# Attention, spline MLP and convolution block on one core: order of SyncE's queue, spline tap transfers, and the place of the joint convolution product

## The edit

SyncE's queue carries row maxima, then swaps, before the inverses. The basis is loaded tap by tap, one tap a step, when the tap's product has been made; the finished rows go out in three transfers (steps 0, 2 and 4 of the next batch), from two buffers in turn. VectorE makes the rotary product right behind the row maximum. Turning and splitting of k and q are put elsewhere in steps 1 and 2, the normalisation one step later. The joint product is made at steps 1 and 2 in the bank U and copied out by ScalarE at steps 2 and 3; its operands are loaded during startup, one of them into the upper half of X.

```diff
@@ TensorE
+            def join_conv(m):
+                if m == 0:
+                    pe.wait_ge(conv_loaded, 32)
+                    pe.wait_ge(rope_mul, LEAD)
+                    pe.wait_ge(qnope_done, LEAD)
+                else:
+                    pe.wait_ge(u_copied, 1)
+                for k in range(4):
+                    last = pe.matmul(U, lhsT=winx_s[:, k, m * P:(m + 1) * P], rhs=wconv_s[:, k, :],
+                                     start=k == 0, stop=k == 3)
+                last.then_inc(cw_joined, 1)
...
             def step(n):
-                if s == 2 and 1 <= b < NB - 1:
-                    turn_k(t, 1)
-                if s == 3 and 1 <= b < NB - 1:
-                    turn_q(t, 1)
...
+                if s == 2 and 1 <= b < NB - 1:
+                    turn_q(t, 1)
                 if n % 2 == 0 and 0 <= n // 2 - 1 < GROUPS:
                     values(n // 2 - 1)
...
+                if 1 <= n <= 2:
+                    join_conv(n - 1)
...
+                if s == 1 and 1 <= b < NB - 1:
+                    turn_k(t, 1)
                 if s == 5 and b + 2 < NB:
                     latents(t, 2, 0)
-                if s == 7 and b + 2 < NB:
+                if s == 6 and b + 2 < NB:
                     latents(t, 2, 1)
...
-                    if k == 0 and least == NCH - 1 and j == 4:
-                        join_conv()
@@ ScalarE
-                act.dma_start(basis_s[:].rearrange("p m c -> p (m c)"), basis[b]).then_inc(basis_loaded, 16)
...
+            def load_tap(b, m):
+                act.wait_ge(tap_mul, (b - 1) * TAPS + m + 1)
+                act.dma_start(basis_s[:, m, :], basis[b][:, m * HID:(m + 1) * HID]).then_inc(basis_loaded[m], 16)
+                if m == TAPS - 1:
+                    act.dma_start(ctrl_s[:], ctrl[b]).then_inc(ctrl_loaded, 16)
...
-                act.dma_start(Wn[:, :, b, :], rows_s[:]).then_inc(rows_kept, 16)
+                if b > 0:
+                    act.wait_ge(rows_kept[w], 16 * b)
+                act.dma_start(Wn[:, w, b, :], rows_s[:, b % 2, w, :]).then_inc(rows_kept[w], 16)
+
+            def load_conv():
+                act.dma_start(wconv_s, w_conv).then_inc(conv_loaded, 16)
+                act.dma_start(winx_s[:], w_inx).then_inc(conv_loaded, 16)
+
+            def conv_keep(m):
+                act.wait_ge(cw_joined, m + 1)
+                copy(Cx_raw[:, m, :], U).then_inc(conv_kept, 1)
...
             def step(n):
+                if 2 <= n <= 3:
+                    conv_keep(n - 2)
...
-                if s == 0 and b >= 1 and n < LAST:
-                    rows(b - 1)
-                if s == 3 and 1 <= b < NB - 1:
-                    split_q(t, 1)
+                if s in (0, 2, 4) and b >= 1 and n < LAST:
+                    rows(b - 1, s // 2)
+                if b + 1 < NB and s >= 2:
+                    load_tap(b + 1, s - 2)
...
-                if s == 7 and n + 1 < LAST:
-                    load_taps(b + 1)
...
             x_norm(t0, 1)
+            load_conv()
             q_nope(t0, 0, Q)
@@ VectorE
                 if n + 1 < LAST:
                     maxima(n + 1)
...
+                if n + LEAD < LAST:
+                    rope(t, s + LEAD)
...
-                if n + LEAD < LAST:
-                    rope(t, s + LEAD)
-                if n + 2 < LAST:
-                    q_rest(n + 2)
...
+                if n % 2 == 1 and 0 <= (n - 3) // 2 < GROUPS - 1:
+                    inverse((n - 3) // 2)
@@ GpSimd
-                if n % 2 == 0 and 0 <= (n - 4) // 2 < GROUPS - 1:
-                    normalise((n - 4) // 2)
+                if n % 2 == 1 and 0 <= (n - 5) // 2 < GROUPS - 1:
+                    normalise((n - 5) // 2)
@@ SyncE
             for n in range(LAST + 4):
-                if n % 2 == 0 and 0 <= (n - 4) // 2 < GROUPS:
-                    inverses_spread((n - 4) // 2)
                 if n + 1 < LAST:
                     max_rows(n + 1)
                 if n == 0:
                     swap(3)
+                if n + LEAD < LAST:
+                    swap(n + LEAD)
+                if n % 2 == 0 and 0 <= (n - 4) // 2 < GROUPS:
+                    inverses_spread((n - 4) // 2)
                 if n % 2 == 1 and 0 <= (n - 3) // 2 < GROUPS:
                     inverses_out((n - 3) // 2)
-                if n + LEAD < LAST:
-                    swap(n + LEAD)
```

More of the change, by code:

```diff
@@ L114, in build @@
         mvare, mrstd = one(top, "mvare", [P, CT]), one(top, "mrstd", [P, CT])
+        Cx_raw = one(top, "Cx_raw", [P, KT, CONV])
+        winx_s = one(top, "winx_s", [P, 4, HID])
+        wconv_s = X[:, NTILE // 2 * HID:].rearrange("p (k c) -> p k c", k=4)
         early = ExitStack()
@@ L145, in build @@
         ctrl_s = one(attn, "ctrl_s", [P, 3, TAPS])
-        rows_s = one(attn, "rows_s", [P, 3, HID])
+        rows_s = one(attn, "rows_s", [P, 2, 3, HID])
         sprod = one(attn, "sprod", [P, 3, HID])
@@ L180, in build @@
         H = pair(top, "H", [P, 4, CHUNK])
-        wconv_s = one(top, "wconv_s", [P, 4, CONV])
-        winx_s = one(top, "winx_s", [P, 4, HID])
         winz_s = one(top, "winz_s", [P, KT, CONV])
@@ L231, in build @@
         x_added = sem("x_added")
-        basis_loaded, rows_kept = sem("basis_loaded"), sem("rows_kept")
+        first_basis, ctrl_loaded, rows_kept = sem("first_basis"), sem("ctrl_loaded"), [sem(f"rows_kept_{w}") for w in range(3)]
+        basis_loaded = [sem(f"basis_loaded_{m}") for m in range(TAPS)]
         tap_mul, tap_add = sem("tap_mul"), sem("tap_add")
@@ L237, in build @@
         cw_loaded, cw_joined, cw_hi, cw_lo = sem("cw_loaded"), sem("cw_joined"), sem("cw_hi"), sem("cw_lo")
+        conv_loaded, conv_kept = sem("conv_loaded"), sem("conv_kept")
         gate_full, up_full, down_done = sem("gate_full"), sem("up_full"), sem("down_done")
@@ L362, in turn_q @@
                 if bank is U:
-                    pe.wait_ge(u_copied, 1)
+                    pe.wait_ge(conv_kept, 2)
                 for i in range(TT):
@@ L419, in values @@
                 pe.wait_ge(exp_done, 4 * m + 4)
+                if m < 2:
+                    pe.wait_ge(conv_kept, m + 1)
                 if m > 0:
@@ L447, in turn_unit @@
                 w, r = UNITS[u]
-                pe.wait_ge(rows_kept, 16 * (2 * r + 2))
+                pe.wait_ge(rows_kept[w], 16 * (2 * r + 2))
                 if u == 1:
@@ L690, in tap_products @@
             def tap_products(t, m):
+                if t.b == 0:
+                    act.wait_ge(first_basis, 16)
+                else:
+                    t.need(act, basis_loaded[m], 16, 0)
                 if m == 0:
-                    t.need(act, basis_loaded, 32, 32)
-                    t.need(act, rows_kept, 16, 0)
+                    t.need(act, ctrl_loaded, 16, 16)
+                    if t.b >= 2:
+                        for w in range(3):
+                            act.wait_ge(rows_kept[w], 16 * (t.b - 1))
                 if m >= 2:
@@ L697, in tap_products, with load_taps, rows @@
                 for w in range(3):
-                    last = copy((rows_s if m == 0 else sprod)[:, w, :], basis_s[:, m, :], scale=ctrl_s[:, w, m:m + 1])
+                    last = copy((rows_s[:, t.b % 2] if m == 0 else sprod)[:, w, :], basis_s[:, m, :], scale=ctrl_s[:, w, m:m + 1])
                 last.then_inc(tap_mul, 1)
-            def load_taps(b):
-                if b > 0:
-                    act.wait_ge(tap_mul, b * TAPS)
-                act.dma_start(basis_s[:].rearrange("p m c -> p (m c)"), basis[b]).then_inc(basis_loaded, 16)
-                act.dma_start(ctrl_s[:], ctrl[b]).then_inc(basis_loaded, 16)
-            def rows(b):
-                if b == 0:
+            def load_taps():
+                act.dma_start(basis_s[:].rearrange("p m c -> p (m c)"), basis[0]).then_inc(first_basis, 16)
+                act.dma_start(ctrl_s[:], ctrl[0]).then_inc(ctrl_loaded, 16)
+            def load_tap(b, m):
[3 more added lines that the diff above has]
+                    act.dma_start(ctrl_s[:], ctrl[b]).then_inc(ctrl_loaded, 16)
+            def rows(b, w):
+                if b == 0 and w == 0:
                     act.wait_ge(bo_kept, PAIRS // 2)
                 act.wait_ge(tap_add, (b + 1) * (TAPS - 1))
-                act.dma_start(Wn[:, :, b, :], rows_s[:]).then_inc(rows_kept, 16)
+                if b > 0:
[7 more added lines that the diff above has]
+                copy(Cx_raw[:, m, :], U).then_inc(conv_kept, 1)
             def next_x(b):
                 tiles = slice(b * TT, (b + 1) * TT)
+                if b >= NB // 2:
+                    act.wait_ge(cw_joined, KT)
                 act.dma_start(X[:, :].rearrange("p (t d) -> p t d", d=HID)[:, tiles, :],
@@ L781, in step @@
                     exps(n, 1)
+                if s == 2 and 1 <= b < NB - 1:
+                    split_q(t, 1)
                 if n % 2 == 0 and 0 <= n // 2 - 1 < GROUPS:
@@ L794, in step @@
                 if n == LAST - 1:
```

(44 more changed lines are left out.)

## What the kernel has to compute

```python
x = x + attn(layernorm(x))    # 8 batches x 256 rows x 256; 16 heads, q latent 192, kv latent 64, rotary 64
x = x + ffn(layernorm(x))     # inter = silu(h @ gate.T) * (h @ up.T); inter @ down.T, inner width 1024
x = x + mixer(layernorm(x))   # below
x = x + ffn(layernorm(x))

# attn: per head q = [q_nope, rope(q_rope)], k = [k_nope, rope(k_rope)]; softmax(q k^T * scale) v; then o_w
# ffn: gate, up and down are cubic-spline interpolations of 2033 control points each:
#      w[i] = sum over taps of basis[tap, i] * ctrl[first + tap]      (6 taps cover a row of 256)
# mixer: x, z = split(h @ W_in.T); x = x @ conv_w.T; y = x * D; (y * silu(z)) @ W_out.T
#        (W_in's first half and conv_w are two matrices in a row, so conv_w @ W_in[:512] is one joint product)
```

## Baseline

| | |
|---|---|
| device time, median of 3 | 777.26 us |
| the profiled execution: time / span | 779.61 / 777.8 us |
| busy: PE, DVE, ACT, POOL | 95%, 61%, 47%, 36% |
| chain that ended last: PE / DVE / issue / DMA | 85% / 7% / 4% / 1% |
| 80 to 400 us (most of attention): PE busy | 298.6 of 320 us |
| PE's waits, 45 to 425 us, all before a matmul of L83: with no releaser in the profile / for DVE Qt / for DVE QT_lo | 20.5 us in 17 / 3.5 in 6 / 2.9 in 1 |
| the longest PE wait near each batch's end: 82-94, 129-145, 178-190, 225-237, 271-290, 321-333, 368-380 us | 2.3, 1.8, 2.2, 1.9, 2.9, 2.1, 3.8 us |
| granted clock in the same seven stretches | 0.86, 1.00, 1.00, 0.86, 0.91, 1.00, 0.72 |
| DMA issue to landing, median: row maxima (1 KB) / swaps (64 KB) / basis (768 KB) / finished rows (384 KB) | 2.1 / 2.0 / 4.7 / 5.5 us |
| the slowest landing of row maxima | 6.1 us |
| chain of work that ended last, joint product (L593) | 6.87 us |

### Profiler output for the unedited kernel

One profiled execution on the slowest core, in us unless ns is written; L12 is line 12 of the kernel. 1 busy time (PEld: TensorE's weight loads), 2 busy tenths in 40 slices (PEclk: granted clock), 3 DMA queues, 4 the chain that ended last, 5 costly groups with the idle time before them and its releaser, 6 DMA issues.

```text
span 777.8 us, 12511 instructions
## 1 busy us (share of the span) xinstructions
PE 736.7 (95%) x4260; PEld 601.6 (77%) x4260; DVE 472.6 (61%) x840; ACT 367.1 (47%) x696; POOL 276.2 (36%) x250
## 2 busy tenths in 40 slices
PE   9779898998999989899899999999999999999997
PEld 8756667666767767677577888888788888888886
DVE  5887568676686766877585453635566564536232
ACT  3567475674756647566566333323133333333321
POOL 7587556566665746756362000000000100000000
PEclk9999999999999999999899999999999999999999
DMA  9342323223241232414211300000000000000000
GB/s 266 90 122 62 90 64 102 50 67 94 70 110 36 70 94 52 113 41 99 63 39 50 136 1 1 0 0 1 1 1 0 1 1 0 28 1 27 1 27 28
DMA packets 51783, 40.78 MB, mean 52 GB/s; under 512 B 32400, under 2 KB 40208, under 8 KB 51600
## 3 DMA queue, kind: packets, MB, share of 16 engines
q1 hardware_dynamic: 43872, 26.57, 13.5%
q10 hardware_dynamic: 7856, 13.51, 6.0%
HBM read 26.16 MB, written 2.23 MB: 36 GB/s over the span
## 4 chain that ended last, share of the span: by engine, by line
PE 85%; DVE 7%; issue 4%; ACT 1%; DMA 1%; POOL 1%; SPq 0%; DVEq 0%; ACTq 0%; POOLq 0%
PE ps L83 20%; PE ps L84 19%; PE ps L85 19%; PE ps L441 7%; PE ps L424 7%; PE ps L398 3%; PE ps L295 3%; DVE Qt L971 2%; DVE negmax L952 2%; PE ps L301 1%; PE ps L386 1%; PE ps L385 1%; PE ps L593 1%; DMA turned<-Qt 1%; DVE QT_lo L856 1%
## 5 line engine op out<-in xcount | busy, mean ns | idle before, releaser
L952 DVE TENSOR_REDUCE negmax<-ps 128x4 fp32r<-128x1024 f32 x64 | 78.2, 1223 | 89.3 <-PE ps L398 88.8
L1103 DVE SCALAR_TENSOR_TENSOR htmp<-ps,silu 128x512 f32<-128x512 f32 x64 | 44.3, 692 | 141.2 <-PE ps L85 131.5
L630 ACT ACTIVATE H_hi<-htmp 128x512 fp32r<-128x512 f32 x80 | 50.6, 632 | 128.0 <-DVE htmp L1103 128.0
L1305 POOL TENSOR_TENSOR mrstd<-mvare,half 128x4 f32<-128x4 f32 x12 | 16.4, 1369 | 266.1 <-DVE mvare L1080 266.0
L1216 POOL TENSOR_TENSOR Qt<-Qt,turned 128x512 f32<-128x512 f32 x64 | 83.3, 1302 | 62.3 <-issue 46.9
L816 ACT ACTIVATE silu<-ps 128x512 f32<-128x512 f32 x80 | 47.9, 599 | 106.6 <-PE ps L85 106.6
L1266 POOL TENSOR_TENSOR rows_s<-rows_s,sprod 128x768 f32<-128x768 f32 x40 | 74.8, 1871 | 43.8 <-ACT sprod L630 42.8
L679 ACT ACTIVATE E<-ps 128x512 f32<-128x512 f32 x128 | 72.6, 591 | 37.5 <-PE ps L85 32.6
L971 DVE TENSOR_TENSOR Qt<-ps,cs_s 64x1024 f32<-64x1024 f32 x63 | 77.4, 1228 | 2.9 <-PE ps L386 1.0
L83 PE MATMUL ps<-QT_hi,kT_hi 128*128 128x512 f32 x128 | 54.0, 422 | 20.5 <-issue 17.5
L84 PE MATMUL ps<-Wd_lo,H_hi 128*128 128x256 f32 x256 | 72.4, 283 | 0.0
(11 more groups left out here) (164 smaller groups left out, 1849.5 us busy)
## 6 DMA issues: line engine op xcount, KB each, us to landing
rB<-rdram SPq DMA_DIRECT2D x64, 128.0 KB, 2.9
turned<-Qt SPq DMA_DIRECT2D x126, 64.0 KB, 2.0
basis_s<-in_basis ACTq DMA_DIRECT2D x8, 768.0 KB, 4.7
Wn<-rows_s ACTq DMA_DIRECT2D x8, 384.0 KB, 5.5
QT_hi<-negmax SPq DMA_DIRECT2D x128, 1.0 KB, 2.1
wo_s<-in_wo ACTq DMA_DIRECT2D x4, 512.0 KB, 4.4
out_x<-X SPq DMA_DIRECT2D x4, 512.0 KB, 2.9
wqb_s<-in_wqb SPq DMA_DIRECT2D x2, 768.0 KB, 8.6
```

What stands on the lines that cost most here:

```text
L630: return act.activation(dst, src, ACT.Copy, **kw)
L952: dve.tensor_reduce(negmax[:, n % 2, :, :], ps[:, 0:2, :].rearrange("p i (j k) -> p i j k", k=SEQ), AX.X, ALU.max, negate=True).then_inc(m ...
```

## Expected

The prediction took TensorE to bound the kernel: 777.3 - 13.5 (stalls) - 5 (clock) + 0 (joint product) = 758.8, rounded up for new small waits to 760 us, range 750 to 771; faster 0.86, same 0.07, slower 0.07.

## Timing with the edit

The kernel now needs 3.3% less time.

The changed kernel takes 750.33 us (median of 4 runs, 748.02 to 753.01), the kernel before 777.02 us in the same comparison (4 runs, 771.49 to 779.5). The ratio is 0.9667, 95% interval 0.9605 to 0.973: 26.7 us less.

A forecast was written before the change was run, and what follows sets the result against it.

The forecast's parts named there:

- All three terms of its sum: Against 777.3 us: stalls -13.5 us, clock loss about -5 us, joint product together about 0.
- The seven waits: TensorE's stalls near each batch's end in attention, 17.0 us in all; four fifths expected to go, -13.5 us.
- About 5 us of the clock loss: Granted clock behind some stalls, 0.72 to 0.91 in four stretches, worth about 8.5 us; about 5 us expected back.
- 768 KB of basis and 384 KB of finished rows: Near each batch's end ScalarE queues both within 1.5 us; small transfers such as row maxima suffer behind them, stalling TensorE.
- Puts row maxima and swaps before the inverses; the reordering adds little: New order on SyncE; reordering on VectorE and GpSimd should add little, as neither is full in attention.
- together about 0: Joint product: MLP -6.9 us, 7 us back at steps 1 and 2, 2 absorbed, first swaps delayed about 2.
- The way to the other side: Nine smaller transfers delay maxima and swaps 0.3 us at each of 56 steps, startup product costs 6 more: about 782 us.

## Review

### Why the prediction was right in its main mechanism and too small in its sum

The forecast was 760 us, 17 us less than before; measured were 750.33 us, 26.7 less, which is at the lower end of the stated range of 750 to 771. All three terms of its sum were too small.

**Main cause.** The gain comes from no longer loading the spline basis as one transfer of 768 KB. With the divided transfers alone, in the old order and with the joint product in its old place, the kernel took 755.18 us against 778.73 (23.6 us less). With the basis back in one issue, and the rows still divided (three in a row) and double buffered, it took 777.68 against 777.99 us. The row maxima of 1 KB issued behind the 768 KB did not land before them: in the trace before, the load was issued at 224.09 and the row maxima at 224.30 and 224.88, they landed after 4.5, 4.5 and 4.9 us, the last at 229.8, and TensorE's key scores began at 229.90. The median landing of row maxima is 2.1 us; behind the basis, once per batch, it was up to 6.1 us.

**The seven waits, "four fifths of them go".** The forecast took 13.5 of their 17.0 us. All seven went: after the change no wait of TensorE from 45 to 400 us is longer than 1.4 us. With the smaller ones, TensorE's idle time in attention fell by 18.2 us, from 25.7 to 7.5, so this term was 4.7 us too small.

**"About 5 us of the clock loss".** The forecast summed the clock over four stretches only, to 8.5 us, and took a part of it. From 62 to 396 us the granted clock was 0.97 before and 1.00 after, and the same 1846 matmuls of attention kept TensorE busy for 9.1 us less (331.8 and 322.7 us). So this term was 4.1 us too small. TensorE's clock fell from its level of 2.4 GHz behind some waits (0.72 granted from 368 to 380 us, around a wait of 3.8 us), and once the waits were gone it stayed there. Idle time and clock give 18.2 + 9.1 = 27.3 us, which is what attention lost in the trace.

**"768 KB of basis and 384 KB of finished rows".** The forecast blamed both. With the basis spread and the rows whole again at 384 KB the kernel took 754.91 us, as fast as with both divided. Nor is the pile of both needed: in the trace before the rows were issued at 225.56 us, behind both row maxima, and in the kernel with SyncE's order alone changed they went out 6 us behind the basis, and row maxima still took up to 5.9 us. The whole basis with the rows spread over the steps was not run.

**"Puts row maxima and swaps before the inverses; the reordering adds little".** Small in the full change, but not harmless by itself. With the transfers divided and all orders changed, the product in its old place, the kernel took 756.26 us against 755.18 with the transfers alone. Without the divided transfers, the orders cost: all of them together 12.1 us (790.83 us), SyncE's alone 25.3 us (804.06 us). In the latter, GpSimd waited 91.2 us for inverses that were now queued behind a swap. A row maximum was in any case issued ahead of the inverses that it was thought to wait behind (224.30 against 230.07 us in the trace before): what was late was its landing. The row maxima of the next step did stand behind the inverses (231.24 behind 230.07), but no wait of TensorE followed there. Why all orders together lengthen the batch-end waits to 23.0 us with whole transfers was not tried; a likely part is that half of the latents' matmuls moved from step 7 to step 6, so that less work covers the late landing.

**The joint product, "together about 0".** The forecast took 6.9 us off the MLP, put 7.0 us back at the start, hid 2 of them and lost 2 to late first swaps. The MLP did shorten by 6.9 us, from 358.1 to 351.2. The start grew by 3.7 us only, up to the second values product. So the term was -3 us in the traces. The step that was off is the idle time of the start, which was to hide 2 us: the product's matmuls took 3.59 + 3.70 us there and the first swaps came 1.5 us later (27.11 for 25.62 us), so about 5 us were hidden. From 45 to 60 us TensorE was idle for 4.8 us before and for 0.7 after. With the product alone put back, start and MLP differ by 2.7 us from the full change and the medians by 5.9 (756.26 and 750.33 us).

**The way to the other side.** It supposed that nine transfers spread over each batch delay the small ones by 0.3 us at most steps. They did not: the medians of row maxima and swaps are 2.0 us after, 2.1 and 2.0 before. Nor did the product cost 6 us at the start, as above.

**What in the one transfer holds up the small ones.** It is not the packet's length: with the same single issue but the basis laid out in rows of 1 KB (12976 packets on ScalarE's queue for 7856) the kernel took 783.16 us. It is not the row buffer, as above. It is what was handed over ahead of the small transfer in one issue. From 224.3 to 227 us in the trace before, the DMA engines took 92 packets of the basis and none of SyncE's queue, though the row maxima were issued at 224.30:

```profile
q10 hardware_dynamic: 92, 0.57, 63.3%
```

With six issues of 128 KB, 0.5 us apart (762.14 us), a row maximum issued 0.2 us behind the first landed in 2.2 us, and TensorE's waits without a releaser were 5.8 us in all, no more than the 6.7 with one tap a step (755.18 us). Its own loss is mostly ScalarE's time: the six issues took 3.1 us where the single one takes 0.3, and TensorE waited 6.9 us for exponentials, once at each batch's end. Why the engines finish one issue before they turn to the other queue the runs do not show.

The Trainium skill, "DMA: Bandwidth & Descriptors", section "Queues, rings and completion order", states that each DMA engine goes round the queues that have work, and that it drains a whole packet of one, typically 9 to 17 descriptors and at most 64, before it switches. The basis in rows of 6 KB is 128 rows, 8 for each of 16 engines; by that rule, as an estimate, an engine can finish its whole share in one turn, and the trace agrees (none of SyncE's packets until 227 us). In rows of 1 KB it is 48 for each engine; row maxima landed in up to 6.4 us, against 6.1 with rows of 6 KB, so that run fits the upper limit that the page gives and not its typical size. The same page, section "Issuing engines are not separate DMA queues", says that transfers started by different engines run on the same DMA engines and interleave; that the small ones on SyncE's queue slow down behind a load on ScalarE's agrees with the shared engines.

### What to carry to other kernels

Look for a wait that comes once per outer iteration and has no releaser in the profile, then read which bulk transfer was issued just ahead of it on any queue, and compare the small transfer's usual landing with its slowest and with the moment when the bulk lands. Divide a prefetch that isn't urgent into several issues and place one in each step, as issues in a row hold up the engine that makes them; in these runs neither shorter packets nor an earlier place in the small transfer's own queue did the same. When a wait at TensorE is to go, price the clock over the whole stage and not only beside the wait; and move a queue's entries together with the engines that wait for them.

### What the runs showed of the hardware

- A transfer of 1 KB that lands in 2.1 us took up to 6.1 us behind one transfer of 768 KB on another queue; behind six issues of 128 KB in a row up to 4.7 us, and with single ones of 128 KB spread over the steps up to 3.7 us (4.0 in the full change).
- In the trace before, row maxima issued 0.2 and 0.8 us behind the 768 KB landed 0.2 and 1.2 us after them (228.8 and 229.8 for 228.6 us).
- Six issues of 128 KB in a row kept ScalarE's queue for 3.10 us, one issue of 768 KB for 0.34 us.
- Three row transfers of 128 KB or one of 384 KB made no difference (755.18 and 754.91 us), while one basis transfer of 768 KB for six cost 15.5 us (777.68 and 762.14 us).
- Waits of 1.8 to 3.8 us in front of TensorE cost more than themselves: the seven of 17.0 us came with a granted clock of 0.97 over 334 us, and when they were gone it was 1.00 and the same matmuls took 9.1 us less.
